# A retention, cross-attention and ternary feed-forward layer: head variances by a power on GpSimd, value weights centred by a product, query-major mixing

### What does this kernel compute?

```python
Y = einsum("bnst,bntv->bnsv", ret, V)
...
mu = Yg.mean(-1, keepdims=True)
var = Yg.var(-1, keepdims=True)
Yn = ((Yg - mu) / jnp.sqrt(var + EPS)).reshape(B, S, nheads * d)
Yn = Yn * gn_weight + gn_bias
G = X @ W_G
gate = G * jax.nn.sigmoid(G)
return gate * Yn @ W_O
...
score = jnp.einsum('bhqd,bhkd->bhqk', qh, kh) / math.sqrt(HEAD_DIM)
attn = jax.nn.softmax(score, axis=-1)
out = jnp.einsum('bhqk,bhkd->bhqd', attn, vh)
...
return out @ Wfc.T + bfc
...
x = _layernorm(x + _L0_attn_ref(...), axis=-1)
x = _layernorm(x + _L0_xattn_ref(...), axis=-1)
x = _layernorm(x + _L0_ffn_ref(...), axis=-1)
```

### What was edited?

The centring of the value weights becomes four products of the transposed weights, which the host now lays out, with a 128x128 centring matrix that is loaded; ScalarE copies the high part out of PSUM and VectorE subtracts it. The Newton rounds go: VectorE adds the epsilon and GpSimd raises 128x32 variances to the power -0.5. The context values are one product in place of two on split parts. The mixing takes the transposed probabilities as the stationary operand and 18 columns (two heads of 8 values and a one) as the moving one, so that queries lie on partitions; 32 inverses per query are taken instead of 256, and the normalized rows are transposed on TensorE and copied by ScalarE. The clearing of the block-diagonal values goes from GpSimd to the start of VectorE's list, both ternary products go earlier in VectorE's list, and the lists of all engines are reordered.

```diff
     return {"c_ident": np.eye(P, dtype=f), "c_xpos": xpos.reshape(P, -1), "c_decay": decay.reshape(P, -1),
-            "c_small": small, "c_pick": pick.reshape(P, -1), "c_ones": ones.reshape(P, -1),
+            "c_centre": np.where(p[:, None] // HD == p[None, :] // HD, np.eye(P) - 1.0 / HD, 0).astype(f),
+            "c_small": small, "c_pick": pick.reshape(P, -1),
             "c_spread": spread.reshape(32, -1)}
...
-        vx_bd = sb("vx_bd", [P, 2, NB, TP, XG, 2, 32])
+        vx_bd = sb("vx_bd", [P, 2, NB, TP, XG, 2, XD + 1])
+        o_rec = per_block("o_rec", [P, TP, XHEADS])
+        o_q = per_block("o_q", [P, TP, D])
...
+
+            def value_weights():
+                landed(eng, "v_in")
+                landed(eng, "centre_in")
+                for kc in range(KC):
+                    for mc in range(KC):
+                        mm = eng.matmul(banks[0][1][:, kc, mc * P:(mc + 1) * P], v_raw[:, mc, kc * P:(kc + 1) * P],
+                                        centre[:, :], start=True, stop=True)
+                mm.then_inc(S["w_vc"], 1)
...
             def ctx_values():
 
-                done(eng, "cTl", 1)
+                landed(eng, "kv_in")
+                landed(eng, "c0_in")
+                landed(eng, "c1_in")
                 tile_done(eng, "rm", 1, 1)
                 for n in range(NB):
                     for t in range(TP):
                         toks = slice(t * P, (t + 1) * P)
                         at = (n * TP + t) * XG * XD
                         mm = split_product(big[:, 2, 0, at:at + XG * XD],
-                                           [(a[n][:, kc, toks].bitcast(F32), kv_raw[:, 1, kc, :])
-                                            for a in (cT_lo, cT_hi) for kc in range(KC)])
+                                           [(cT_in[n][:, kc, toks], kv_raw[:, 1, kc, :]) for kc in range(KC)])
                 mm.then_inc(S["vx_ps"], 1)
 
...
 
             def prob_values(n, t):
 
-                landed(eng, "ones_in")
+                done(eng, "w_one", 1)
                 part_done(eng, "xp", n, 2 * t)
                 part_done(eng, "xp", n, 2 * t + 1)
                 done(eng, "vbd", 0)
                 if n == 1:
                     part_done(eng, "xd", 1, 2)
-                o = pv_bank[n][t]
                 for c in range(KC):
-                    for b in range(2):
+                    for r in range(4):
                         for jj in range(2):
-                            for r in range(4):
-                                eng.matmul(o[32 * r:32 * r + 32, 0, c * P + b * SEQ:c * P + (b + 1) * SEQ],
-                                           vx_bd[:, b, n, t, 4 * c + r, jj, :],
-                                           pT[n][:, r, c, jj, b * SEQ:(b + 1) * SEQ],
-                                           start=(jj == 0), stop=(jj == 1), tile_position=(0, 32 * r))
-                    for jj in range(2):
-                        for r in range(4):
-                            mm = eng.matmul(o[32 * r:32 * r + 32, 1, c * P:(c + 1) * P],
-                                            ones[:, jj, :], pT[n][:, r, c, jj, :],
-                                            start=(jj == 0), stop=(jj == 1), tile_position=(0, 32 * r))
+                            for b in range(2):
+                                head = 4 * (4 * c + r) + 2 * jj
+                                mm = eng.matmul(pv_heads[n][t][b * SEQ:(b + 1) * SEQ, head:head + 2, :]
+                                                .rearrange("p h e -> p (h e)"),
+                                                pT[n][:, r, c, jj, b * SEQ:(b + 1) * SEQ],
+                                                vx_bd[:, b, n, t, 4 * c + r, :, :].rearrange("p h e -> p (h e)"),
+                                                start=True, stop=True)
                 mm.then_inc(S["pv"], 1)
+
+            def mixed_transposes(n, t):
+
+                tile_done(eng, "od", n, t)
+                for c in range(KC):
+                    mm = eng.transpose(pv_bank[n][t][:, 0, c * P:(c + 1) * P], o_q[n][:, t, c * P:(c + 1) * P],
+                                       ident[:, :])
+                mm.then_inc(S["oq"], 1)
 
             def cross_out(n):
                 landed(eng, "wfc_in")
-                tile_done(eng, "od", n, 1)
+                tile_done(eng, "ot", n, 1)
                 out_rows(n, lambda t, kc: oT[n][:, t, kc, :], wfc_sb, "o2")
 
...
             query_key(0, WQ)
             query_key(0, WK)
+            query_key(1, WQ)
             query_key(1, WK)
-            query_key(1, WQ)
+            value_weights()
+            gate_inputs(0)
+            ret_scores(0)
             values(0)
-            ret_scores(0)
-            gate_inputs(0)
             gate_inputs(1)
-            ret_values(0)
+            ret_values(0, 0)
             ret_scores(1)
+            ret_values(0, 1)
             values(1)
             variances(0)
-            ret_values(1)
+            ctx_keys(0)
+            ret_values(1, 0)
             rstd_rows(0)
-            ctx_keys(0)
+            ret_values(1, 1)
             rstd_spread(0)
+            ctx_keys(1)
             variances(1)
-            ctx_keys(1)
+            weight_means()
             ret_out(0)
             ctx_values()
             x1_transposes(0)
             rstd_rows(1)
-            weight_means()
             rstd_spread(1)
             cross_queries(0)
             value_spread()
...
             prob_transposes(1, 1, 1)
             feed_forward(0, 0)
+            mixed_transposes(1, 0)
             feed_forward(0, 1)
             prob_values(1, 1)
             feed_forward(0, 2)
+            mixed_transposes(1, 1)
             feed_forward(0, 3)
             cross_out(1)
             hidden_out(0)
...
 
+            def value_weight_high():
+                done(eng, "w_vc", 0)
+                copy(w_hi[:, WV, :, :], banks[0][1]).then_inc(S["w_hi"], 1)
+
...
-                    for jj in range(2):
-                        dst = vx_bd[rows, :, :, :, :, jj, (2 * jj + h) * XD:(2 * jj + h + 1) * XD]
-                        mm = copy(dst.rearrange("p s n t g d -> p (s n t g) d"), src)
+                    dst = vx_bd[rows, :, :, :, :, h, 0:XD]
+                    mm = copy(dst.rearrange("p s n t g d -> p (s n t g) d"), src)
                 mm.then_inc(S["vbd"], 1)
+
+            def mixed_out(n, t):
+                tile_done(eng, "oq", n, t)
+                copy(oT[n][:, t, :, :].rearrange("p c s -> p (c s)"), pv_bank[n][t][:, 0, :]).then_inc(S["ot"], 1)
 
             def cross_queries(n):
...
             input_high("xT", 1)
             gate_weight_high()
+            value_weight_high()
+            query_parities(0)
             cross_query_high()
-            query_parities(0)
-            weight_signs(0)
-            weight_sizes(0)
+            input_high("cT", 0)
+            input_high("cT", 1)
+            gate_tanh(0)
             value_parities(0)
             query_parities(1)
-            gate_tanh(0)
             gate_tanh(1)
+            cross_key_high()
+            weight_signs(0)
             gate_times_norm(0)
-            gate_times_norm(1)
-            gate_times_bias(0)
-            cross_key_high()
-            input_high("cT", 0)
             squares(0)
             value_parities(1)
+            weight_sizes(0)
             weight_signs(1)
             weight_sizes(1)
             squares(1)
-            input_high("cT", 1)
+            gate_times_norm(1)
+            gate_times_bias(0)
             cross_keys(0)
             cross_keys(1)
             cross_values()
...
 
-            def value_weights():
-
-                v_heads = v_raw[:, :, :].rearrange("p k (h d) -> p (k h) d", d=HD)
-                landed(eng, "v_in")
-                eng.tensor_reduce(v_mean[:, :], v_heads, AX.X, ALU.add).then_inc(S["w_mean"], 1)
-                eng.wait_ge(S["w_mean"], 1)
-                eng.tensor_scalar(v_mean[:, :], v_mean[:, :], 1.0 / HD, None, ALU.mult).then_inc(S["w_mean"], 1)
-                eng.wait_ge(S["w_mean"], 2)
-                eng.tensor_tensor(v_heads, v_heads, bcast(v_mean[:, :], 2, HD), ALU.subtract)\
-                   .then_inc(S["w_mean"], 1)
-                eng.wait_ge(S["w_mean"], 3)
-                eng.tensor_copy(w_hi[:, WV, :, :], v_raw[:, :, :]).then_inc(S["w_mean"], 1)
-                eng.wait_ge(S["w_mean"], 4)
-                eng.tensor_tensor(w_lo[:, WV, :, :], v_raw[:, :, :], w_hi[:, WV, :, :], ALU.subtract)\
+            def zero_cross():
+                eng.memset(vx_bd[:, :, :, :, :, :, :].rearrange("p s n t g j c -> p (s n t g j c)"), 0.0)\
+                   .then_inc(S["w_zbd"], 1)
+                done(eng, "w_zbd", 0)
+                for h in range(2):
+                    column = vx_bd[h * SEQ:(h + 1) * SEQ, :, :, :, :, h, XD]
+                    eng.memset(column.rearrange("p s n t g -> p (s n t g)"), 1.0).then_inc(S["w_one"], 1)
+
+            def value_weight_low():
```

(123 more changed lines are left out.)

24 lines of the change are left out of this document (6 added, 18 removed).

### What does the profiler show before the change?

The page is one execution under the profiler, slowest core; times in us unless marked ns, Lnnn a source line. Parts: engine busy times, 40 slices in busy tenths (PEclk is TensorE's granted clock), DMA queues, the critical chain, the costliest instruction groups (busy, mean ns, idle before and its releaser), DMA issues.

```text
span 120.8 us, 3182 instructions; the slowest of 8 cores (117.7 to 120.8 us)
## 1 busy us (share of the span) xinstructions
PE 89.8 (74%) x1352; PEld 78.0 (65%) x1352; DVE 90.2 (75%) x168; ACT 62.7 (52%) x96; POOL 32.3 (27%) x40
## 2 busy tenths in 40 slices
PE   0099800799866799987896977899957989959910
PEld 0099700789765699984584765676835979949910
DVE  0249999987199586673987999999964995566791
ACT  4432066676969678047406763644717895018200
POOL 8400598034030000300008400000030078940240
PEclk9999995579999999999859999999999999999995
DMA  1989999960000000000000000000000000000005
GB/s 39 246 268 292 293 310 310 308 205 5 5 3 8 5 0 0 0 5 0 0 0 0 5 0 0 5 0 0 5 0 5 0 5 0 0 0 0 8 0 174
DMA packets 7086, 7.59 MB, mean 63 GB/s; under 512 B 1664, under 2 KB 6144, under 8 KB 7072
## 3 DMA queue, kind: packets, MB, share of 16 engines
q1 hardware_dynamic: 6800, 7.13, 19.6%
q10 hardware_dynamic: 272, 0.26, 0.6%
HBM read 6.86 MB, written 0.52 MB: 61 GB/s over the span
## 4 chain that ended last, share of the span: by engine, by line
PE 49%; DVE 23%; ACT 11%; issue 7%; DMA 6%; SPq 1%; POOL 1%; POOLq 0%; DVEq 0%; ACTq 0%
PE pair L427 7%; PE pair L540 7%; PE pair L476 6%; PE big L284 6%; DMA xT_in<-in_xt 6%; DVE gate_w L989 4%; PE pair L297 4%; ACT heads_b L612 4%; PE big L458 3%; PE big L297 2%; DVE v_mean L847 2%; PE pair L284 2%; PE pair L355 2%; DVE heads_b L859 2%; DVE w2q L1006 2%
## 5 line engine op out<-in xcount | busy, mean ns | idle before, releaser
L1171 POOL TENSOR_TENSOR rstd<-rstd,minus_half 128x1 f32<-128x1 f32 x12 | 6.6, 580 | 56.9 <-DVE rstd L959 56.9
L612 ACT ACTIVATE heads_b<-pair 128x1024 f32<-128x1024 f32 x8 | 8.2, 1025 | 12.8 <-PE pair L476 12.8
L975 DVE TENSOR_REDUCE e_max<-big 128x16 f32<-128x1024 f32 x8 | 9.8, 1221 | 3.1 <-PE big L458 3.0
L476 PE MATMUL pair<-ident,heads_a 128*128 128x128 f32 x64 | 9.0, 285 | 3.4 <-DVE gate_w L994 1.2
L476 PEld LDWEIGHTS pair<-ident,heads_a 128*128 128x128 f32 x64 | 7.4, 148 | 6.0 <-issue 4.4
L728 ACT ACTIVATE heads_a<-heads_a 128x1024 f32<-128x1024 f32 x8 | 8.4, 1055 | 4.8 <-DVE heads_a L983 4.8
L983 DVE TENSOR_TENSOR heads_a<-big,e_max 128x1024 f32<-128x1024 f32 x8 | 9.8, 1223 | 0.2
L458 PE MATMUL big<-v_kx,gate 32*64 32x256 f32 x128 | 8.7, 387 | 1.3 <-ACT vx_bd L612 1.3
L540 PE MATMUL pair<-w2q,w_lo 128*128 128x256 f32 x32 | 8.1, 291 | 0.0
L540 PE MATMUL pair<-w2q,w_hi 128*128 128x256 f32 x32 | 7.8, 282 | 0.0
L284 PE MATMUL pair<-w_hi,T_lo 128*128 128x256 f32 x8 | 2.3, 378 | 7.3 <-DVE w_lo L854 7.3
(11 more groups left out here) (150 smaller groups left out, 277.3 us busy)
## 6 DMA issues: line engine op xcount, KB each, us to landing
w_raw<-in_w SPq DMA_DIRECT2D x2, 1024.0 KB, 11.6
xT_in<-in_xt SPq DMA_DIRECT2D x2, 256.0 KB, 5.4
decay<-in_c_decay SPq DMA_DIRECT2D x1, 512.0 KB, 9.1
cT_in<-in_ct SPq DMA_DIRECT2D x2, 256.0 KB, 7.4
x_in<-in_x SPq DMA_DIRECT2D x2, 256.0 KB, 7.9
out<-x_b SPq DMA_DIRECT2D x4, 128.0 KB, 1.8
heads_a<-in_wqk ACTq DMA_DIRECT2D x1, 256.0 KB, 4.7
heads_a<-in_wqk SPq DMA_DIRECT2D x1, 256.0 KB, 6.4
```

The lines of the kernel that those rows point to most:

```text
L476: mm = eng.transpose(banks[n][r][:, q // 2, q % 2 * P:(q % 2 + 1) * P], flat[:, at:at + P], ident[:, :])
L612: return eng.activation(o, a, ACT.Copy)
L975: eng.tensor_reduce(e_max[n][:, heads], score_rows(half), AX.X, ALU.max).then_inc(S["xm"], 1)
L1171: eng.tensor_tensor(r, r, minus_half[:, 0:1], ALU.pow).then_inc(S[f"po{k}"], 1)
```

### How long did it take before?

| | before |
|---|---|
| time, median of 3 runs | 122.94 us (122.55 to 123.47) |
| profiled execution | 122.63 us; its span on the slowest core 120.8 us |
| busy: TensorE matmul, VectorE, ScalarE, GpSimd | 89.8, 90.2, 62.7, 32.3 us |
| chain that ended last, by engine | PE 49%, DVE 23%, ACT 11%, issue 7%, DMA 6% |
| 14.3 to 22.0 us: busy PE, DVE, ACT, POOL | 0.40, 7.56, 4.50, 6.45 us |
| 58 to 93 us (softmax): busy PE, DVE, ACT | 29.63, 30.66, 16.96 us |
| 93 us to the end: busy PE, DVE, ACT | 20.45, 19.46, 11.94 us |

### Did it help?

Run time went up by 10.5%.

The changed kernel takes 135.76 us (134.60 to 137.97) where the kernel before takes 123.03 us; the ratio is 1.105 (95% interval 1.098 to 1.113). "The median core" is the middle one of all cores in the executions of a kernel.

The account below looks back on a forecast made before the run. Where the change acts, dependency chains between engines were taken to bound the kernel, not one full engine. Gains of 6 + 1.5 + 0.5 + 0.5 + 2.5 = 11 us gave 112 us, range 107.5 to 117.

Parts of the forecast that it names:

- The start: Value-weight centring by four matmuls, clearing at VectorE's idle start, second block's rotations following at once: decayed scores about 6 us earlier.
- The power: GpSimd power on 32 columns in place of the 2.6 us Newton chain: estimated 1.5 to 2.5 us, gain 0 to 1.
- The danger: Power cost growing with columns, 0.4 us each: two powers 26 us against 5, time about 127 us; slower by over 1%: 0.06.
- A TensorE that no longer idles: Stage behind the decayed scores: a further 1 to 2 us from TensorE no longer idling, 1.5 us in the sum.
- The cross values at half their work: Dropping the splits halves the cross values' products, given 3.52 us by the chain of waits; counted at 0.5 us.
- Ternary products and ScalarE's weight passes moved ahead: Both ternary products leave VectorE's softmax stage and, moved ahead, take back part of that gain; no separate size given.
- The softmax stage: A 2.34 us ternary product and 1.4 us of each 1.75 us reciprocal leave VectorE; net gain 2 to 3 us.
- the ways to the other side: Ways the change could turn out slower; strongest named: power cost growing with columns. Slower by over 1%: 0.06.
- Nothing in the feed-forward: From about 93 us on TensorE is the limit, so no gain was expected there.

### Why was the prediction wrong?

It forecast 112 us and a gain from each part; the kernel went from 123.03 to 135.76 us. Two parts of the change each make it slower by themselves, and they are the main cause: the power on GpSimd, which delays every core ahead of the cross-attention, and the query-major mixing, in which the clock of single cores falls to half for 20 us and more. The power, put alone into the kernel before, gives 131.16 us (ratio 1.064, interval 1.059 to 1.069). The query-major mixing alone gives 129.53 us (122.45 to 130.88): in four of five executions one to five cores take 124.9 to 128.7 us at mean granted clocks of 0.84 to 0.87, against a median core of 118.6 us, while none of 26 executions of the kernel before has a core at such a clock. Its one profiled execution is the fifth, so there the half clock is seen in spans and mean clocks only. Taken out again, with the power undone and the ternary products and weight passes moved out of the way in both kernels, the new mixing takes 7.3 us with it: 131.09 us become 123.8 us. The profiled executions, one of each kernel, show where each part costs its time:

| kernel | first cross scores start, eight cores | from there to the end |
|---|---|---|
| before | 53.9 to 56.2 us | 63.5 to 65.3 us |
| changed | 58.4 to 63.3 us | 63.8 to 64.5 us on six cores; 74.3 and 71.3 us on cores 1 and 3, at half clock for 20 us and more |
| before with the power alone | 60.2 to 64.8 us | 63.5 to 66.8 us |
| changed, power undone | 57.6 to 59.6 us | 63.9 to 64.8 us |
| changed, power and mixing undone, ternary products and weight passes moved out of the way | 52.5 to 57.4 us | 63.4 to 66.0 us |

Undoing the power in the changed kernel gives 126.39 us, undoing the mixing 129.11 us, undoing both 127.7 us. The parts don't add up. Why isn't shown: the power delays all that stands ahead of the mixing, and whether a core is caught goes with the moment at which its clock falls in it.

- **The start, forecast 6 us earlier and counted in full in the sum: the first half right, the second failed.** The first decayed scores start at 20.58 us (core 7) instead of 26.35 us, since VectorE no longer centres the value weights and clearing on GpSimd no longer stands beside it. Before, a scaling of 128x32 numbers took 2.92 us during that clearing and ended with it (17.87 and 17.85 us), and a VectorE step of the same shape took 0.18 us elsewhere. The Trainium skill, "SBUF — State Buffer", section "SBUF: two separate sides", says that VectorE and GpSimd share a port pair under an exclusive lock; the slow step beside the clearing agrees with it. But little of the gain gets through: with power and mixing undone and the ternary products and weight passes moved out of the way, the decayed scores start as early (19.5 to 21.7 us), the cross scores only 0.9 us earlier than before at the median, and the time is 123.8 us, ratio 1.008.
- **The power, forecast 1.5 to 2.5 us for 32 columns and a gain of 0 to 1 us: this step failed.** It takes 5.44 us, twice per core and both times in the chain that ended last, against 2.6 us of Newton rounds. Behind the wait the clock falls too: with the power alone in the kernel before, the products behind the first power took 11.51 us on the slowest core at a mean granted clock of 0.56, and 6.74 us at 1.00 in the kernel before. The estimate that went into the sum had no row behind it: the trace before had only the single column with its 0.58 us. The danger was named, as a cost that grows with the columns, and that is what happened, at 0.157 us per column where the warning had 0.4 us. Its number is no hit, though: 26 us of powers in place of 5 us of Newton chains would have given 133.5 us (112.5 us, the forecast without the power's gain, and 21 us more), not the stated 127 us, and with the measured 5.44 us the same sum gives 118 us. What lies between that and 135.76 us is the fallen clock and gains that did not come, none of which the warning held; that the time came out on its side is in part luck.
- **A TensorE that no longer idles gives 1 to 2 us more: this step failed.** New waits took the old one's place: 3.33 us behind the first power on core 7, and 3.11 us in the first block's retention values, which now fall into the input loads and for which the profile shows no wait on an engine. The mean granted clock fell from 0.934-0.954 to 0.845-0.927.
- **The cross values at half their work, counted at 0.5 us: half the work is right.** The 3.52 us of before are 1.89 us, but they aren't what the norm waits for, so the 0.5 us are not shown.
- **Ternary products and ScalarE's weight passes moved ahead, forecast as "part of it" taken back: too small.** With the Newton rounds and the old mixing in both, moving this work out of the way took the kernel from 127.7 to 123.8 us and the median core from 123.6 to 118.8 us. In the changed order with the Newton rounds back, three passes of 1.9 us stand ahead of the second block's squares, and the first ternary product of 2.35 us ahead of the first norm sum.
- **The softmax stage, forecast 2 to 3 us shorter: this step failed.** From the start of the first mixing to the low part of the second norm it took 24.0 us before (core 0). It takes 22.4 us on core 7, 1.6 us less, and 33.5 us on core 1, at a mean clock of 0.59. From the first cross scores to the end even the undisturbed cores gain nothing: 63.9 us at the median before and after. The reciprocals did shrink as forecast, from 1.75 to 0.36 us. What the forecast priced was VectorE's time; that the new products could take TensorE's clock away was in no term of the sum and not among the ways to the other side.
- **Nothing in the feed-forward: about right.** From that low part to the end it is 28.5 us before and 29.2 us after on core 7.

What stays open: which core is caught. On the seven cores with the long stretch in three profiled kernels the first mixing takes 2.54 to 2.83 us, on the 33 others of the five profiled kernels with this mixing 2.05 to 2.48 us, so the clock falls early in it on the caught ones; what decides that moment isn't shown. Open too is whether the long stretch needs these products at all, since with the power kept and the mixing undone two cores stood at half clock from 42 to 60 us, ahead of the cross scores. With power, mixing and weight work all undone TensorE still waits up to 4.2 us in the first block's retention values, until 28.5 to 29.7 us, and its granted clock is 0.72 from 22 to 40 us on the slowest core, where before had 0.91; that these two eat the gain of the start was not tried by itself.

### What carries over to other kernels?

Price an operation on GpSimd at the width at which it will run: here the row of one column (0.58 us) said little about 32 (5.44 us). When a change makes TensorE's products narrower or lets it wait in new places, read the granted clock core by core before and after, since one core at half clock sets the time of eight. Split each core's span at a point that all kernels share, here the first cross scores: that told the delay of all cores from the half clock of a few. A gain at the start counts only if the next list in fixed order (here ScalarE's weight passes) doesn't stand in front of what was brought forward.

### What did the runs show of the hardware?

- A power on GpSimd costs 0.58 us for 128x1 and 5.44 us for 128x32.
- Inside the first mixing with 64 stationary and 18 moving columns the granted clock fell from full to half (2.4 to 1.2 GHz) and stayed there on seven cores of three profiled kernels; on one of them TensorE was busy for 17.37 of 18.00 us meanwhile. Two cores of the kernel with the old mixing and the power stayed at half clock as well, on one with TensorE busy for 17.54 of 18.00 us. The Trainium skill, "TensorE: Matmul & The Clock Gate", section "What's actually happening", says that activity releases the throttle and idleness brings it; here a TensorE with hardly any idle time stayed at the lower level, and the measurement decides.
- The seven cores with the long stretch took 71.3 us (two) or 74.3 to 74.4 us (five) from the first cross scores to the end, the others of the same three kernels 63.8 to 64.8 us.
- The retention values that moved into the input loads stopped for 3.11 us on core 7 and 3.66 us on core 1 without a wait that the profile names, and went on at 29.3 and 29.1 us, as the last loads ended (29.35 and 28.98 us). A 16 KB transfer of the instruction queue falls into the stop (26.75 to 27.78 us on core 1); that TensorE waited for it isn't shown.
